# A two-layer graph kernel on eight cores: the first loads put into one queue in order of need, later item and x loads issued by GpSimd, feature groups made one or two units later

## The chip, the cores and the metric

The kernel runs on the 8 cores of one Trainium2 chip. Each core computes 1,250 of the 10,000 output rows, with no exchange between cores. The time is the device time in microseconds of the slowest core.

## The reference, cut to what matters

```
x    : 10000 x 128      adj : 10000 x 10000      item : 10000 x 128
h    = item @ W_item.T + b_item
x    = layernorm(x + relu(adj @ h + (x @ W_user.T + b_user)))
msg  = x @ W + B
w    = where(adj < 1, exp(-(1/adj - 1)**2 / 0.5), 0)
out  = layernorm(x + w @ msg)
```

Both layers need adj in float32. Every core needs the first layer for all 10,000 rows, since msg of all rows goes into its own 1,250 rows of the second layer; so each core reads all of adj (about 400 MB) once.

## The kernel before, in words

**Tiles, blocks, units.** The 10,000 nodes are cut into 79 tiles of up to 128 (`Plan`, L14 to L63): 69 of other cores' nodes and 10 of the core's own. The output rows of the first layer are cut into 9 blocks: 8 of 1,024 rows and one of 558; beside them stand the own 1,250 rows. A *unit* is one load of adj and the matmuls on it: for a block, two tiles (128 partitions x 2 x 1,024 elements, 1,024 KB; three tiles in the last block), for the own rows one tile (128 x 1,250). There are 436 units, and every loop over `x` in the engines' programs is a loop over them. Block 0 is units 0 to 45, with own units among them at 10, 17, 24, 31 and 38.

**What is done on a unit.** SP loads it into one of 7 buffers `raw` (L461; from unit 7 on it first waits for `multiplied`, the matmuls of the unit 7 back). ScalarE (ACT) rounds it to `high` (L610; 3 buffers, so it waits for the matmuls 3 units back). VectorE (DVE) makes `low = raw - high` (L773). TensorE (PE) does three sets of matmuls: `feat_high` x high (L823), `feat_low` x high (L827), `feat_high` x low (L832). In the first layer the stationary operand is h, as the pair `feat_high`, `feat_low`, kept in SBUF for all 79 tiles.

**Feature groups.** h is made while block 0 runs, in 20 groups of four tiles, in order of need (`self.groups`, L172 to L185). A group `o` passes six steps: its item columns are loaded into one of three buffers (L510: two in `y`, one in `x1_own`; from the fourth group on after the matmuls of group o-3, `feat_product`); PE multiplies them with W_item (`features`, L794 to L803, 8 weight loads and 8 matmuls in the records, L801); DVE adds the bias (`feature_bias`, L635); ACT rounds to `feat_high` (L539); DVE subtracts to `feat_low` (L642); PE may use it (the wait at L818, on the group of the unit's tiles). In which unit's turn a step stands is given in `place_stages`, as a distance before the first unit `x` that uses the group: load at x-9, matmuls at x-5, bias at x-2, both halves at x-1, none below 0. Groups 0 and 1 are multiplied ahead of the loop (L805), and group 0 is also finished there. The groups are first used at units 0, 2, 4, 6, 8, 10, 11, 13, 15, 17, 18, 20, 22, 25, 27, 29, 32, 34, 41, 43.

**Who issues which DMA.** SP issues the units and, at the end, the rereads of stored weights and the output. ACT issues everything else but for the weights: ahead of its loop W_item, three item groups, b_item, and four constants (L527 to L534), later in its loop the other 17 item groups (L510), nine loads of x (L518, L522) and the x of the own rows (L525). Each of the later ones has a wait on ACT ahead of it: for `feat_product` (L507), `y_ready` (L521, L524) or `feat_low_ready` (L517). GpSimd (POOL) makes an identity matrix, then stores 12 tiles of early weights (L497) and reloads 3 (L500), in their order of use.

**The second layer.** The weights of one tile go through six passes on DVE and ACT (mask, log, invert, square, exp; L768, L603, L599, L757 or L595, L590 or L587), placed 0 to 5 units after the own unit's turn. The matmuls on them are L867. After a block's end its sums go through relu, x, layernorm and the message product (L558, L686, L695 to L725, L890).

```
            put("x_load", self.block_end[b - 1] + 8, b)
        put("x_load", 6, 0)
...
            for stage, d in dict(item_load=9, features=5, feat_bias=2, feat_high=1, feat_low=1).items():
```

Of the kernel before, what the change touches and what calls it, by code (L numbers as in the profile page):

```python
# [9 lines left out]
class Plan:  # L10
# [108 lines left out]
    def place_stages(self):  # L119
# [11 lines left out]
        for u, (_, _, x) in enumerate(self.uses):  # L131
            for stage, d in dict(w_mask=0, w_log=2, w_invert=3, w_act_square=4, w_dve_square=3, w_exp=5).items():
                put(stage, x + d, u)

# [44 lines left out]
        self.groups_first = 2  # L179
        for stage, x in dict(feat_bias=1, feat_high=2, feat_low=2).items():  # L180
            put(stage, x, 1)
        for o, (x, _) in enumerate(order[2:], 2):
            for stage, d in dict(item_load=9, features=5, feat_bias=2, feat_high=1, feat_low=1).items():
                if stage != "item_load" or o >= 3:
                    put(stage, max(x - d, 0), o)  # L185
# [6 lines left out]
def two_graph_layers(nc, adj, x_t, item_t, w_item_t, w_user_t, w_msg, b_item, b_user, b_msg, out):  # L192
# [16 lines left out]
    assert pl.groups_first <= ITEMS  # L209
# [4 lines left out]
    with ctx:  # L214
# [74 lines left out]
        consts_loaded = sem("consts_loaded")  # L289
        items_loaded = [sem(f"items_loaded{i}") for i in range(ITEMS)]  # L290
# [164 lines left out]
        def _(sync):  # L455

            for x in range(UNITS):
                if x >= RAW:
                    sync.wait_ge(multiplied, x - RAW + 1)
# [26 lines left out]
        def _(pool):  # L486
# [6 lines left out]
            for u, (kind, t, _) in enumerate(pl.uses):  # L493
                slot, rows = u % WBUFS, TILE[t]
                if kind == "early":
                    pool.wait_ge(weighted, u + 1)
                    pool.dma_start(w_dram[pl.STORED.index(t), 0:rows, :], weights[slot][0:rows, :]).then_inc(weights_stored[slot], 16)  # L497
                elif kind == "reread":
                    wait_weights_free(pool, u)
                    pool.dma_start(weights[slot][0:rows, :], adj_of(pl.unit_of_own[t])).then_inc(weights_loaded[slot], 16)  # L500

        @block.scalar
        def _(act):
            nc.scalar.preload_act_table_set("natural_log_exp_and_others")
            def load_items(o):
                if o >= ITEMS:
                    act.wait_ge(feat_product, o - ITEMS + 1)  # L507
                cols = sum(TILE[t] for t in group(o))
                at = pl.TILE_AT[group(o)[0]]
                act.dma_start(item[o % ITEMS][:, 0:cols], item_t[:, at:at + cols]).then_inc(items_loaded[o % ITEMS], 16)  # L510

            def load_inputs(x):
                for o in pl.stage("item_load", x):
                    load_items(o)
                for b in pl.stage("x_load", x):
                    if b == LAST:
                        act.wait_ge(feat_low_ready, GROUPS)  # L517
                        act.dma_start(x_last, x_t[:, pl.BLOCK_AT[b]:pl.BLOCK_AT[b] + pl.WIDTH[b]]).then_inc(x_last_loaded, 16)  # L518
                    else:
                        if b > 0:  # L520
                            act.wait_ge(y_ready, 2 * b)  # L521
                        act.dma_start(x_blk[:, 0:WIDE], x_t[:, pl.BLOCK_AT[b]:pl.BLOCK_AT[b] + WIDE]).then_inc(x_loaded, 16)  # L522
                for _ in pl.stage("own_x_load", x):
                    act.wait_ge(y_ready, 2 * LAST)  # L524
                    act.dma_start(x_blk[:], x_t[:, pl.OTHERS:N]).then_inc(x_own_loaded, 16)  # L525

            act.dma_start(w_item_sb[:], w_item_t).then_inc(w_item_loaded, 16)  # L527
            for o in range(ITEMS):
                load_items(o)
# [261 lines left out]
        def _(pe):  # L791
# [13 lines left out]
            for o in range(pl.groups_first):  # L805
                features(o)
# [153 lines left out]
```

## Time and profile before

| | |
|---|---|
| device time, three runs | 1446.79, 1442.17, 1438.45 us (median 1442.17) |
| the profiled execution's own time | 1442.97 us |
| its span, slowest core (core 7) | 1441.2 us |
| spans of the cores 0 to 7 | 1418.4, 1401.3, 1403.1, 1411.9, 1402.5, 1415.9, 1429.0, 1441.2 us |
| PE, DVE, ACT, POOL busy on core 7 | 93%, 79%, 75%, 1% |
| DMA | 428.59 MB, mean 297 GB/s |
| chain that ended last, by engine | PE 69%, DMA 17%, DVE 6%, ACT 4%, issue 3% |

The span runs from the first to the last instruction of one core. A share is busy time over span. Matmuls are pipelined and the records have them overlap, so a PE at 93% isn't a PE at its peak. "DMA share" is the mean busy share of the core's 16 DMA engines. The chain is followed back from the last instruction, at each step to what released it.

### The profile page before, as it was taken

The numbers are of one execution on the slowest core, as the hardware profiler recorded it, in microseconds if no ns is written. First come the engines' busy times: TensorE is split into PE (matmuls) and PEld (weight loads), VectorE is DVE, ScalarE is ACT, GpSimd is POOL, SyncE is SP. The second block draws the span as 40 slices with busy tenths as digits, with TensorE's granted clock in tenths as the row PEclk, the third lists the DMA queues.
The fourth block names the chain that finished last, engine by engine and source line by source line (L and its number), as shares of the span: only waits on it lengthen the run. The fifth ranks groups of instructions, "written<-read, shape, count | busy, mean of one in ns | idle before, by whom it ended". The sixth has DMA issues, their size and how long they took to land.

```text
span 1441.2 us, 14945 instructions; the slowest of 8 cores (1401.3 to 1441.2 us)
## 1 busy us (share of the span) xinstructions
PE 1338.6 (93%) x5920; PEld 1038.0 (72%) x5920; DVE 1141.2 (79%) x998; ACT 1074.9 (75%) x796; POOL 9.0 (1%) x22
## 2 busy tenths in 40 slices
PE   2679889999999899999999899999999999999986
PEld 2558666776787678777877687767776777788873
DVE  1569767977897699878988799779987898798863
ACT  1457656877897688868888789878887898698831
POOL 0000000000000000000000000000000000000000
PEclk9999999999999999999999999999999999999999
DMA  8569999999999999999999999999999999997771
GB/s 249 204 222 294 292 291 328 325 329 272 325 344 296 293 308 337 328 279 332 331 335 300 309 330 342 328 292 334 341 336 277 331 347 331 296 323 247 238 240 39
DMA packets 72168, 428.59 MB, mean 297 GB/s; under 512 B 8113, under 2 KB 10387, under 8 KB 33443
## 3 DMA queue, kind: packets, MB, share of 16 engines
q1 hardware_dynamic: 64851, 408.03, 86.9%
q10 hardware_dynamic: 5184, 10.57, 2.6%
q0 software_dynamic: 2064, 9.04, 1.8%
q8 instruction: 47, 0.77, 0.2%
q14 instruction: 22, 0.18, 0.1%
HBM read 419.61 MB, written 8.00 MB: 297 GB/s over the span
## 4 chain that ended last, share of the span: by engine, by line
PE 69%; DMA 17%; DVE 6%; ACT 4%; issue 3%; ACTq 0%; DVEq 0%
PE stream L832 16%; PE stream L823 16%; PE stream L827 16%; DMA raw<-adj 15%; PE second_own L867 8%; DVE low L773 3%; ACT high L610 3%; PE first_own L832 2%; PE both_own L867 2%; PE first_own L827 2%; PE first_own L823 2%; DMA b_item_bc<-b_item 2%; DVE weights L768 1%; PE stream L846 1%; PE spare L890 1%
## 5 line engine op out<-in xcount | busy, mean ns | idle before, releaser
L773 DVE TENSOR_TENSOR low<-raw,high 128x2048 fp32r<-128x2048 f32 (+5 forms) x436 | 883.9, 2042 | 221.5 <-ACT high L610 220.8
L610 ACT ACTIVATE high<-raw 128x2048 fp32r<-128x2048 f32 (+5 forms) x436 | 744.2, 1713 | 264.0 <-DMA raw<-adj 178.5
L823 PE MATMUL stream<-high,feat_high 128*128 128x512 f32 (+5 forms) x1422 | 390.4, 396 | 52.3 <-ACT high L610 50.6
L832 PE MATMUL stream<-low,feat_high 128*128 128x512 f32 (+5 forms) x1422 | 375.8, 386 | 14.2 <-DVE low L773 13.8
L827 PE MATMUL stream<-high,feat_low 128*128 128x512 f32 (+5 forms) x1422 | 369.9, 382 | 0.0
L823 PEld LDWEIGHTS stream<-high,feat_high 128*128 128x128 f32 (+3 forms) x1422 | 255.2, 189 | 113.7 <-ACT high L610 68.0
L832 PEld LDWEIGHTS stream<-low,feat_high 128*128 128x128 f32 (+3 forms) x1422 | 256.5, 189 | 85.1 <-DVE low L773 38.1
L827 PEld LDWEIGHTS stream<-high,feat_low 128*128 128x128 f32 (+3 forms) x1422 | 261.5, 190 | 52.5
L867 PE MATMUL second_own<-weights,msg 128*128 128x512 f32 (+1 forms) x268 | 126.3, 594 | 0.0
L768 DVE SCALAR_TENSOR_TENSOR weights<-raw 128x1250 f32<-128x1250 f32 (+2 forms) x76 | 110.5, 1454 | 0.7 <-PE both_own L867 0.7
L599 ACT ACTIVATE weights<-weights 128x1250 f32<-128x1250 f32 (+2 forms) x79 | 97.5, 1234 | 4.9 <-PE second_own L801 4.9
L603 ACT ACTIVATE weights<-weights 128x1250 f32<-128x1250 f32 (+2 forms) x79 | 97.6, 1236 | 1.7 <-DVE weights L768 1.1
L867 PEld LDWEIGHTS second_own<-weights,msg 128*128 128x128 f32 (+1 forms) x268 | 47.0, 190 | 35.2 <-issue 32.0
L757 DVE SCALAR_TENSOR_TENSOR weights<-weights 128x1250 f32<-128x1250 f32 (+2 forms) x40 | 58.1, 1454 | 3.2 <-ACT weights L599 3.2
L832 PE MATMUL first_own<-low,feat_high 128*128 128x512 f32 (+3 forms) x158 | 51.8, 409 | 8.6 <-DVE low L773 8.5
L590 ACT ACTIVATE weights<-weights 128x1250 f32<-128x1250 f32 (+2 forms) x40 | 49.4, 1235 | 8.3 <-DVE weights L757 8.2
L823 PE MATMUL first_own<-high,feat_high 128*128 128x512 f32 (+3 forms) x158 | 52.4, 413 | 0.1
L827 PE MATMUL first_own<-high,feat_low 128*128 128x512 f32 (+3 forms) x158 | 50.1, 398 | 0.0
L867 PEld LDWEIGHTS both_own<-weights,msg 128*128 128x128 f32 (+1 forms) x134 | 25.5, 190 | 32.0 <-issue 32.0
L595 ACT ACTIVATE weights<-weights 128x1250 f32<-128x1250 f32 (+2 forms) x39 | 48.1, 1234 | 0.0
L587 ACT ACTIVATE weights<-weights 128x1250 f32<-128x1250 f32 (+2 forms) x39 | 48.1, 1233 | 0.0
L539 ACT ACTIVATE feat_high<-feat 128x512 fp32r<-128x512 f32 (+1 forms) x20 | 12.3, 617 | 40.2 <-DVE feat L635 30.4
(116 smaller groups left out, 557.8 us busy)
## 6 DMA issues: line engine op xcount, KB each, us to landing
raw<-adj SPq DMA_DIRECT2D x288, 1024.0 KB
raw<-adj SPq DMA_DIRECT2D x73, 625.0 KB
raw<-adj SPq DMA_DIRECT2D x24, 837.0 KB
raw<-adj SPq DMA_DIRECT2D x16, 896.0 KB
early_weights<-weights POOLq DMA_DIRECT2D x9, 625.0 KB, 10.3
raw<-early_weights SPq DMA_DIRECT2D x9, 625.0 KB
x_blk<-x_t ACTq DMA_DIRECT2D x8, 512.0 KB, 10.6
raw<-adj SPq DMA_DIRECT2D x8, 512.0 KB
```

What stands on the lines that cost most here:

```text
L587: nc.scalar.activation(w, w, ACT.Exp, scale=-2.0).then_inc(weighted, 1)
L590: nc.scalar.activation(w, w, ACT.Exp, bias=-2.0, scale=-2.0).then_inc(weighted, 1)
L599: nc.scalar.activation(w, w, ACT.Exp, scale=-1.0).then_inc(inverted, 1)
L603: nc.scalar.activation(w, w, ACT.Ln, bias=TINY).then_inc(logged, 1)
L610: nc.scalar.activation(high[x % HALVES][0:rows, 0:cols], raw[x % RAW][0:rows, 0:cols], ACT.Copy).then_inc(high_ready, 1)
L757: nc.vector.scalar_tensor_tensor(w, w, 2.0, w, ALU.subtract, ALU.mult).then_inc(dve_squared, 1)
L768: nc.vector.scalar_tensor_tensor(w, r, 1.0, r, ALU.is_lt, ALU.mult).then_inc(masked, 1)
L773: nc.vector.tensor_tensor(low[x % RAW][0:rows, 0:cols], raw[x % RAW][0:rows, 0:cols], f32(high[x % HALVES][0:rows, 0:cols]), ALU.subtract) ...
L823: nc.tensor.matmul(acc, feat_high[0:rows, t, :], move_high[0:rows, i * wide_all + at:i * wide_all + at + wide], start=starts and i == 0, s ...
L827: nc.tensor.matmul(acc, feat_low[0:rows, t, :], move_high[0:rows, i * wide_all + at:i * wide_all + at + wide], start=False, stop=False, sk ...
L832: last = nc.tensor.matmul(acc, feat_high[0:rows, t, :], move_low[0:rows, i * wide_all + at:i * wide_all + at + wide], start=False, stop=st ...
L867: last = nc.tensor.matmul(sums_own(2, j), message(t), w[0:TILE[t], at:at + wide], start=i == 0 and j < 2, stop=i == TILES - 1, skip_group_ ...
```

## The change

It touches four places.

- **The first loads** move from ACT's queue to SP's, ahead of and among the units: W_item, item group 0, b_item, unit 0, item group 1, unit 1, unit 2, item group 2, unit 3. The first three item groups get semaphores of their own.
- **The four constants** stay on ACT, in its turn of unit 2.
- **The later item loads, the loads of x, and the waits ahead of them** move to GpSimd, whose program becomes a loop over units: item loads, x loads, own x load, then the stores of early weights (at the turn in which ACT makes them) and the reloads (four units ahead of use). The waits are the same.
- **The feature groups:** the first group alone is multiplied ahead of PE's loop. Group 1 has its matmuls after unit 0, its bias at turn 2 and both halves at turn 3. From group 2 on the matmuls stand at x-5 but not before turn o-1 (so groups 2, 3, 4 at turns 1, 2, 3, one, one and none later than before), the bias at x-1 and both halves at x: one unit later than before.

```diff
         for u, (_, _, x) in enumerate(self.uses):
             for stage, d in dict(w_mask=0, w_log=2, w_invert=3, w_act_square=4, w_dve_square=3, w_exp=5).items():
                 put(stage, x + d, u)
+            if self.uses[u][0] == "reread":
+                put("w_reload", x - 4, u)
         message_at = {}
...
                 uses.setdefault(t // per_group, x)
         order = sorted((x, g) for g, x in uses.items())
         self.groups = [g for _, g in order]
-        self.groups_first = 2
-        for stage, x in dict(feat_bias=1, feat_high=2, feat_low=2).items():
-            put(stage, x, 1)
-        for o, (x, _) in enumerate(order[2:], 2):
-            for stage, d in dict(item_load=9, features=5, feat_bias=2, feat_high=1, feat_low=1).items():
-                if stage != "item_load" or o >= 3:
-                    put(stage, max(x - d, 0), o)
+        for o, (x, _) in enumerate(order[1:], 1):
+            if o == 1:
+                at = dict(features=0, feat_bias=2, feat_high=3, feat_low=3)
+            else:
+                at = dict(features=max(x - 5, o - 1), feat_bias=x - 1, feat_high=x, feat_low=x)
+            if o >= 3:
+                at["item_load"] = max(x - 9, 0)
+            for stage, where in at.items():
+                put(stage, where, o)
         self.LAST_X = 1 + max(x for _, x in self.at)
     def stage(self, name, x):
...
     RAW, HALVES, WBUFS, MSGS, ITEMS = 7, 3, 3, 16, 3
     SLOT = 2 * WIDE
     LAST = BLOCKS - 1
     w_dram = nc.dram_tensor("early_weights", (len(pl.STORED), P, OWN), F32, kind="Internal").ap()
...
         w_item_loaded = sem("w_item_loaded")
         b_item_loaded = sem("b_item_loaded")
         consts_loaded = sem("consts_loaded")
+        first_items_loaded = [sem(f"first_items_loaded{i}") for i in range(ITEMS)]
         items_loaded = [sem(f"items_loaded{i}") for i in range(ITEMS)]
         zeroed = sem("zeroed")
         ident_ready = sem("ident_ready")
...
         @block.sync
         def _(sync):
+            def load_items(o):
+                cols = sum(TILE[t] for t in group(o))
+                at = pl.TILE_AT[group(o)[0]]
+                sync.dma_start(item[o][:, 0:cols], item_t[:, at:at + cols]).then_inc(first_items_loaded[o], 16)
+
+            sync.dma_start(w_item_sb[:], w_item_t).then_inc(w_item_loaded, 16)
+            load_items(0)
+            sync.dma_start(b_item_bc[:], b_item.rearrange("(a d) -> a d", a=1).to_broadcast([P, D])).then_inc(b_item_loaded, 16)
             for x in range(UNITS):
+                if x == 1:
+                    load_items(1)
+                if x == 3:
+                    load_items(2)
                 if x >= RAW:
                     sync.wait_ge(multiplied, x - RAW + 1)
                 rows, cols = area(x)
...
             nc.gpsimd.affine_select(out=ident[:], in_=ident[:], compare_op=ALU.not_equal, fill=1.0, base=0,
                                     pattern=[[-1, P]], channel_multiplier=1).then_inc(ident_ready, 1)
-            for u, (kind, t, _) in enumerate(pl.uses):
-                slot, rows = u % WBUFS, TILE[t]
-                if kind == "early":
-                    pool.wait_ge(weighted, u + 1)
-                    pool.dma_start(w_dram[pl.STORED.index(t), 0:rows, :], weights[slot][0:rows, :]).then_inc(weights_stored[slot], 16)
-                elif kind == "reread":
-                    wait_weights_free(pool, u)
-                    pool.dma_start(weights[slot][0:rows, :], adj_of(pl.unit_of_own[t])).then_inc(weights_loaded[slot], 16)
-
-        @block.scalar
-        def _(act):
-            nc.scalar.preload_act_table_set("natural_log_exp_and_others")
             def load_items(o):
-                if o >= ITEMS:
-                    act.wait_ge(feat_product, o - ITEMS + 1)
+                pool.wait_ge(feat_product, o - ITEMS + 1)
                 cols = sum(TILE[t] for t in group(o))
                 at = pl.TILE_AT[group(o)[0]]
-                act.dma_start(item[o % ITEMS][:, 0:cols], item_t[:, at:at + cols]).then_inc(items_loaded[o % ITEMS], 16)
-
-            def load_inputs(x):
+                pool.dma_start(item[o % ITEMS][:, 0:cols], item_t[:, at:at + cols]).then_inc(items_loaded[o % ITEMS], 16)
+
+            for x in range(pl.LAST_X):
                 for o in pl.stage("item_load", x):
                     load_items(o)
                 for b in pl.stage("x_load", x):
                     if b == LAST:
-                        act.wait_ge(feat_low_ready, GROUPS)
-                        act.dma_start(x_last, x_t[:, pl.BLOCK_AT[b]:pl.BLOCK_AT[b] + pl.WIDTH[b]]).then_inc(x_last_loaded, 16)
+                        pool.wait_ge(feat_low_ready, GROUPS)
+                        pool.dma_start(x_last, x_t[:, pl.BLOCK_AT[b]:pl.BLOCK_AT[b] + pl.WIDTH[b]]).then_inc(x_last_loaded, 16)
                     else:
                         if b > 0:
-                            act.wait_ge(y_ready, 2 * b)
-                        act.dma_start(x_blk[:, 0:WIDE], x_t[:, pl.BLOCK_AT[b]:pl.BLOCK_AT[b] + WIDE]).then_inc(x_loaded, 16)
+                            pool.wait_ge(y_ready, 2 * b)
+                        pool.dma_start(x_blk[:, 0:WIDE], x_t[:, pl.BLOCK_AT[b]:pl.BLOCK_AT[b] + WIDE]).then_inc(x_loaded, 16)
                 for _ in pl.stage("own_x_load", x):
-                    act.wait_ge(y_ready, 2 * LAST)
-                    act.dma_start(x_blk[:], x_t[:, pl.OTHERS:N]).then_inc(x_own_loaded, 16)
-
-            act.dma_start(w_item_sb[:], w_item_t).then_inc(w_item_loaded, 16)
-            for o in range(ITEMS):
-                load_items(o)
-            act.dma_start(b_item_bc[:], b_item.rearrange("(a d) -> a d", a=1).to_broadcast([P, D])).then_inc(b_item_loaded, 16)
-            act.dma_start(w_user_sb[:], w_user_t).then_inc(consts_loaded, 16)
-            act.dma_start(w_msg_sb[:], w_msg).then_inc(consts_loaded, 16)
-            act.dma_start(b_msg_bc[:], b_msg.rearrange("(a d) -> a d", a=1).to_broadcast([P, D])).then_inc(consts_loaded, 16)
-            act.dma_start(b_user_col[:], b_user.rearrange("(d a) -> d a", a=1)).then_inc(consts_loaded, 16)
-
+                    pool.wait_ge(y_ready, 2 * LAST)
+                    pool.dma_start(x_blk[:], x_t[:, pl.OTHERS:N]).then_inc(x_own_loaded, 16)
+                for u in pl.stage("w_exp", x):
+                    t, slot = pl.uses[u][1], u % WBUFS
+                    if pl.uses[u][0] == "early":
+                        pool.wait_ge(weighted, u + 1)
+                        pool.dma_start(w_dram[pl.STORED.index(t), 0:TILE[t], :], weights[slot][0:TILE[t], :]).then_inc(weights_stored[slot], 16)
+                for u in pl.stage("w_reload", x):
+                    t, slot = pl.uses[u][1], u % WBUFS
+                    wait_weights_free(pool, u)
+                    pool.dma_start(weights[slot][0:TILE[t], :], adj_of(pl.unit_of_own[t])).then_inc(weights_loaded[slot], 16)
+
+        @block.scalar
+        def _(act):
+            nc.scalar.preload_act_table_set("natural_log_exp_and_others")
             def feature_high_half(o):
                 tiles = group(o)
                 act.wait_ge(feat_ready, o + 1)
...
             feature_high_half(0)
             for x in range(pl.LAST_X):
-                load_inputs(x)
+                if x == 2:
+                    act.dma_start(w_user_sb[:], w_user_t).then_inc(consts_loaded, 16)
+                    act.dma_start(w_msg_sb[:], w_msg).then_inc(consts_loaded, 16)
+                    act.dma_start(b_msg_bc[:], b_msg.rearrange("(a d) -> a d", a=1).to_broadcast([P, D])).then_inc(consts_loaded, 16)
+                    act.dma_start(b_user_col[:], b_user.rearrange("(d a) -> d a", a=1)).then_inc(consts_loaded, 16)
                 for o in pl.stage("feat_high", x):
                     feature_high_half(o)
...
             def features(o):
                 tiles = group(o)
-                pe.wait_ge(items_loaded[o % ITEMS], (o // ITEMS + 1) * 16)
+                if o < ITEMS:
+                    pe.wait_ge(first_items_loaded[o], 16)
+                else:
+                    pe.wait_ge(items_loaded[o % ITEMS], o // ITEMS * 16)
                 if o >= 2:
                     pe.wait_ge(feat_ready, o - 1)
                 for i, t in enumerate(tiles):
...
                                             w_item_sb[:], start=True, stop=True)
                 last.then_inc(feat_product, 1)
-            for o in range(pl.groups_first):
-                features(o)
+            features(0)
             group_of = {t: o for o in range(GROUPS) for t in group(o)}
             for x in range(pl.LAST_X):
```

## Rows read from the trace of the kernel before

**Rows 1.** The page: busy time of each engine, slowest core (core 7).
```profile
PE 1338.6 (93%) x5920; PEld 1038.0 (72%) x5920; DVE 1141.2 (79%) x998; ACT 1074.9 (75%) x796; POOL 9.0 (1%) x22
```

**Rows 2.** Windows, core 7: busy time (matmuls, operations), clock, DMA share, GB/s.
```profile
0.00:40.00 40.00, 10.45 (x38) 8.62 (x39) 4.86 (x9) 5.73 (x4) 0.83 (x7) 1.00 0.82 246
40.00:80.00 40.00, 29.68 (x136) 23.04 (x134) 22.61 (x17) 15.88 (x13) 0.00 (x0) 0.96 0.63 214
80.00:120.00 40.00, 30.64 (x142) 24.13 (x143) 31.73 (x25) 24.93 (x21) 0.65 (x1) 0.96 0.73 222
120.00:160.00 40.00, 39.54 (x195) 32.53 (x194) 35.26 (x26) 32.58 (x25) 1.13 (x2) 1.00 0.98 323
...
1000.00:1100.00 100.00, 98.73 (x426) 76.81 (x425) 82.19 (x67) 79.22 (x55) 0.53 (x1) 1.00 0.98 318
```

**Rows 3.** Waits of core 7 in the stretch from 200 to 400 us, the longest.
```profile
ACT high L610 <- DMA raw<-adj: 44.9, 36, 3.4
```

**Rows 4.** Windows of 2 us at the start of core 7, columns as in Rows 2.
```profile
0.00:2.00 2.00, 0.00 (x0) 0.00 (x0) 0.17 (x4) 1.26 (x1) 0.83 (x7) 1.00 0.07 8
2.00:4.00 2.00, 0.00 (x0) 0.00 (x0) 0.00 (x0) 0.03 (x1) 0.00 (x0) 1.00 0.79 205
```

**Rows 5.** Timeline of core 7 up to the first unit: start, us, instruction.
```profile
3.45 0.78 ACTq L530 DMA_DIRECT2D b_item_bc<-b_item  x1
...
13.16 2.04 PE L801 MATMUL spare<-w_item_sb,y 128*128 128x128 f32 x8 [13.16 <-DMA y<-item_t]
...
27.51 0.69 DVE L635 TENSOR_TENSOR feat<-spare,b_item_bc 128x512 f32<-128x512 f32 x1 [26.53 <-DMA b_item_bc<-b_item]
28.24 0.63 ACT L539 ACTIVATE feat_high<-feat 128x512 fp32r<-128x512 f32 x1 [26.21 <-DVE feat L635]
...
28.90 0.69 DVE L642 TENSOR_TENSOR feat_low<-feat,feat_high 128x512 fp32r<-128x512 f32 x1 [0.69 <-ACT feat_high L539]
29.33 1.91 ACT L610 ACTIVATE high<-raw 128x2048 fp32r<-128x2048 f32 x1 [0.47 <-issue]
```

**Rows 6.** Timeline of core 7: groups 2 and 10 (the first and last of nine in 71.29 us).
```profile
36.17 1.05 PE L801 MATMUL spare<-w_item_sb,x_own 128*128 128x128 f32 x8
37.26 0.33 ACTq L510 DMA_DIRECT2D x_own<-item_t  x1
37.64 1.91 ACT L610 ACTIVATE high<-raw 128x2048 fp32r<-128x2048 f32 x1 [6.40 <-PE spare L801]
39.58 2.29 DVE L773 TENSOR_TENSOR low<-raw,high 128x2048 fp32r<-128x2048 f32 x1 [5.42 <-ACT high L610]
...
107.46 1.05 PE L801 MATMUL spare<-w_item_sb,y 128*128 128x128 f32 x8
```

**Rows 7.** Waits of core 7 in the stretch from 30 to 120 us: total, times, longest.
```profile
ACT high L610 <- PE spare L801: 20.7, 4, 6.4
ACT feat_high L539 <- PE second_own L801: 9.8, 2, 4.9
ACT high L610 <- issue: 7.2, 2, 6.8
...
ACT weights L599 <- PE second_own L801: 4.9, 1, 4.9
```

**Rows 8.** DMA issues of the whole span: count, KB each, median us to landing.
```profile
y<-item_t ACTq DMA_DIRECT2D x12, 256.0 KB, 8.1
...
b_item_bc<-b_item ACTq DMA_DIRECT2D x1, 64.0 KB, 24.0
```

**Rows 9.** The line L497: duration of GpSimd's DMA instructions (min/median/max), and all landings.
```profile
L497 POOL DMA_DIRECT2D early_weights<-weights x12: 531/534/654, 106.7 to 1181.7; - x12
DMA to landing us min/median/max: 5.8/10.3/12.5
```

**Rows 10.** The line L558, core 7: first and last start of the relu on a block's sums.
```profile
L558 ACT ACTIVATE y<-stream,b_user_col x16: 665/675/685, 217.0 to 1272.3; 128x512 f32<-128x512 f32 x16
```

**Rows 11.** A window of core 0, columns as in Rows 2.
```profile
0.00:120.00 120.00, 73.08 (x290) 58.39 (x291) 55.76 (x47) 43.27 (x34) 1.49 (x8) 0.90 0.66 223
```

More of the change, by code:

```diff
@@ L208, in two_graph_layers @@
     LAST = BLOCKS - 1
-    assert pl.groups_first <= ITEMS
     w_dram = nc.dram_tensor("early_weights", (len(pl.STORED), P, OWN), F32, kind="Internal").ap()
```

## The prediction

> **What bounds the kernel now.** The page first: on the slowest core PE is busy 93% of 1441.2 us and DVE 79% [rows 1], which says little, as matmuls are pipelined. The windows say where the time is lost [rows 2]. From 120 us on the 16 DMA engines are busy 0.98 of the time and bring 318 to 323 GB/s, with PE nearly full beside them; ACT still waits for adj there, 36 times in 200 us [rows 3]. So the middle runs at the pace of the loads. The first 120 us don't: DMA shares of 0.82, 0.63 and 0.73, at 246, 214 and 222 GB/s, and PE busy 70.8 us of 120. That is the only long stretch where loads and PE are idle together, and the change is made there.
>
> Two causes can be seen. **The opening:** the first unit's `high` starts at 29.33 us. Group 0's product had started at 13.16, but its bias waited for b_item, a 64 KB load issued at 3.45 that landed 24.0 us later [rows 5, 8]; bias (0.69), high half (0.63), low half and `high` follow at once. **From 30 to 120 us:** ACT sits idle before `high` for 20.7 us with PE's feature product as releaser (after unit 0 for 6.40 us, [rows 6]), 7.2 us more ahead of "issue", and 9.8 and 4.9 us before other work with the same releaser [rows 7]: 42.6 us in all. ACT needs no product for these. Ahead of them in its program stands the load of the item group three further on, which waits for `feat_product`; the load's issue lies right between product and `high` (36.17 plus 1.05, then 37.26, then 37.64, [rows 6]). ACT then can't round ahead, PE stands until ACT and DVE have made the next unit, the 7 buffers stay full, and SP issues nothing. Nine groups take 71.29 us over 8 steps, 8.9 us a group [rows 6].
>
> **The change, part by part.**
>
> *First loads in SP's queue.* The first unit now waits for W_item, group 0, b_item (384 KB together) and unit 0 (1,024 KB). Data flow begins at about 2.3 us (0.07 of the first 2 us and 0.79 of the next were busy, [rows 4]); at the 246 GB/s of the first window [rows 2] 1.6 us for the 0.39 MB and 4.3 for 1.05 MB: 8.2 us. The product (2.04), bias and high half (1.3) [rows 5] fit beside the load of unit 0. Bounds for the first `high`: 8 us, if no landing latency counts, and 17, if group 0 lands no sooner than before (13.16 + 2.04 + 0.69 + 0.63 + 0.5). I take 10, near the lower end because nothing now shares the engines with these loads: 19 us earlier. Groups 1 and 2 queue behind units 0 and 2 and are multiplied after units 0 and 1; unit 0 takes 6.8 us from `high` to the next product (29.33 to 36.17, [rows 5, 6]), more than the 0.26 MB need.
>
> *Item and x loads on GpSimd.* ACT sheds the 42.6 us of waits, and 17 issues of 0.33 us [rows 6], which are not on the path. What stands behind these waits is now only GpSimd's queue: 12 stores, 3 reloads. Its own DMA instruction takes 0.53 us, landing 5.8 to 12.5 us [rows 9], against 8.1 for ACT's item loads [rows 8]. The load of group o can go when PE has done group o-3, and PE wants it 4 units later for groups 5 and 6, 5 to 7 later on: at 3.2 us a unit (12 matmuls and half a group's 8, of 195 in 39.54 us, [rows 2]) 13 us against about 10. Only group 4 has 3 units, just under 10 us, in the crowded opening: a wait of 0 to 14 us (b_item's 24.0 less 10), of which I take 2, from its nearest kin in [rows 8]. The stores of early weights ahead of an item load wait for ACT, at most three units ahead of PE, and the item behind is wanted 4 or more units after; covered. The x loads come 8 units after a block's end, 12 ahead of use: cost nothing. If this cover went, PE would wait in order and all units behind it with it; that is a rival below.
>
> *Four constants in ACT's turn of unit 2.* Four issues at b_item's 0.78 us [rows 5], 3 us in a turn where ACT has idle time; they are used at unit 20. 0 to 3 us; I take 0.
>
> *Groups later.* The work is the same: 0.69 bias, 0.63 high, 0.69 low [rows 5]. Group 1's low half stands after `low` of unit 2, so PE starts unit 2 up to 2.29 + 0.69 = 3 us late, once [rows 5, 6]. From group 2 on both halves come ahead of the unit's own `high`, which takes ACT 1.91 us, so PE, waiting for that, usually finds the low half done; product o waits for bias o-2, which for four or five groups now stands one turn behind it: at most 0.69 each. Together 0 to 6 us of PE time; I take 3, part of it hidden by PE being faster than the loads.
>
> **The sum.** The loads set it. By 120 us 27.3 MB have come (40 us at 246, 214 and 222 GB/s). By rate: 2.3 us start + 27.3 MB at 323 GB/s (84.5) = 86.8 us. By busy time: 0.82, 0.63 and 0.73 of 40 us are 87.2, over 0.98 is 89.0, plus 2.3 is 91.3 [rows 2, 4]. So 28.7 to 33.2 us are there; I take 31. Can PE follow? It did 316 matmuls by 120 us, and 195 in 39.54 us after that [rows 2]: 64 us, plus 10 for the start, 3 for the groups, some 5 while early matmuls take double (a group's 2.04 against 1.05, [rows 5, 6]): 82, under 89. And SP isn't held: seven units and 0.9 MB of the rest take until 28 us at the rate above, while unit 0's buffer is free at about 17. Holes that remain (group 4, group 1, slow first matmuls): 3 us of the 31, as buffers cover the rest. **Gain 28 us**: 1442.97 - 28 = 1415. From 120 us on DMA is already full, so nothing is given back and nothing more is won; the tail is untouched. The profiled execution is 0.8 us over the median of the runs, so the forecast against that median is **1414 us**.
>
> *Where a page speaks against it.* ACT waited 42.6 us, not for DMA issue but for `feat_product` [rows 7]. The Trainium skill (DMA: Bandwidth & Descriptors, "Issuing engines are not separate DMA queues") says that starting DMAs from several engines saves only the sequencer's time to initiate them. By that the move would be worth the 17 issues alone, under 6 us on an engine with slack, and the result would be rival 1, near the opening's gain; but the page speaks of the transfers, and the wait in front of the issue is a matter of this program's order.
>
> **Rivals.**
> 1. *The opening is won, the rest is not:* PE waits at each group, for its halves or for items. For it: both halves now come in the very turn that uses them, and item loads share engines with a full queue of units. Against: ACT has 0.63 us and DVE 1.4 us of work per group, and in the first 120 us ACT is idle for 73 us, DVE for 61 [rows 2]. The 19 us stay, part of the 12 us left goes: gain 12 to 20, time 1423 to 1431; say 1426. Chance 0.14.
> 2. *No measurable gain:* halves on the path of every group, 18 x (0.63 + 0.69) = 24 us back of 31: 1436. Chance 0.05. That the change doesn't take the wait off ACT at all is excluded by the diff.
> 3. *Slower:* GpSimd is late with its descriptors beside a DVE that is busy 79%, and items land late. One group per third of (landing + 1.05 + 0.5): that exceeds today's 8.9 us from a landing of 25 us on, and undoes the opening's 19 us as well from 28 us on (17 groups x 3.4/3 = 19). b_item shows that 24.0 happens, in the opening [rows 8]. At 34 us: 17 x (35.6/3 - 8.9) = 50, less 19: 1474. Against: landings of 5.8 to 12.5 us from GpSimd in the same kernel, and DMA instructions of at most 0.65 us [rows 9]. Chance 0.03.
> 4. *More than forecast:* the DMA share of the head is lower still on other cores (0.66 on core 0, [rows 11], against core 7's mean of 0.73): 0.98 less 0.66 of 120 us is 38 us. If the slowest core of a new run is such a one, 1406. Chance 0.10.
>
> The Trainium skill (SBUF — State Buffer, the box on the "DVE blocks DMA" trap) says that descriptors of GpSimd's DMAs are written by GpSimd, which a DVE instruction in a two-port mode locks out until its end. It is the mechanism of rival 3; with DVE's longest of 2.29 us per load it would add that much to a landing, which the 4 units cover, and the rows on GpSimd's DMAs show no such stretch [rows 9].
>
> **How the numbers follow.** Forecast (1408 to 1420) 0.68; rivals 0.14, 0.05, 0.03, 0.10. A measurement of this kernel can tell about 0.5%, 7 us, from no change. Faster by more: 0.68 + 0.14 + 0.10, less a little for the low end of rival 1: 0.91. Within 0.5%: 0.05 and that little: 0.06. Slower: 0.03. Range: 1404 (33 us by the sum, and some 4 us of run-to-run spread) to 1430 (only most of the opening).
>
> **What would show it.** Right: first `high` at 9 to 13 us on all cores; no wait of ACT with a feature product as releaser beyond 2 us; DMA share of at least 0.93 from 4 to 120 us and the 27.3 MB by 92 us; block 0's sums (at 217.0 us now, [rows 10]) some 30 us earlier, and the same distance kept to the end. Item landings from GpSimd of 8 to 13 us. Wrong: PE waiting at L801 for items for more than a few us in all, at L823 for `feat_low`, DMA share under 0.9 in the head, or a middle that becomes slower than 318 to 323 GB/s and eats the lead.

## The result, and the profile after

The changed kernel takes **1420.53 us** (median of 4 runs, 1417.27 to 1423.84) against 1443.1 us (1438.45 to 1446.79, 4 runs) of the kernel before on the same chip: ratio **0.9856, 95% interval 0.9812 to 0.9900**. That is 22.6 us less; the forecast was 28 less, and the time lies in its range. On a second chip the same kernel gave 0.9925 [0.9891, 0.9960], so 1.4% and 0.75% were both measured, and the gain is one of about one per cent. Ratios leave out executions in which the cores of one die ran at a lower clock and took longer, while medians take in all, so a ratio need not be that of its two medians.

The page of the profiled execution (1420.57 us; core 5 is the slowest):

```profile
span 1418.6 us, 14945 instructions; the slowest of 8 cores (1391.9 to 1418.6 us)
PE 1340.9 (95%) x5920; PEld 1040.5 (73%) x5920; DVE 1141.6 (80%) x998; ACT 1076.6 (76%) x796; POOL 23.6 (2%) x49
...
y<-item_t POOLq DMA_DIRECT2D x10, 256.0 KB, 10.4
b_item_bc<-b_item SPq DMA_DIRECT2D x1, 64.0 KB, 4.9
w_item_sb<-w_item_t SPq DMA_DIRECT2D x1, 64.0 KB, 1.8
b_user_col<-b_user ACTq DMA_DIRECT2D x1, 0.5 KB, 23.6
```

The busy shares have hardly moved from [rows 1]. The windows of core 5 show where the time went (columns as in [rows 2]: window, its length, busy us of PE, PE's weight load, DVE, ACT and POOL, granted clock, DMA share, GB/s):

```profile
0.00:40.00 40.00, 26.19 (x120) 20.99 (x120) 18.91 (x18) 16.52 (x12) 4.76 (x14) 1.00 0.90 277
40.00:80.00 40.00, 34.73 (x165) 26.61 (x165) 31.08 (x23) 24.43 (x19) 3.42 (x7) 1.00 1.00 306
80.00:120.00 40.00, 35.97 (x155) 26.87 (x156) 30.67 (x24) 27.30 (x23) 2.53 (x5) 0.96 0.97 305
120.00:160.00 40.00, 32.87 (x132) 24.55 (x130) 28.22 (x19) 25.97 (x19) 2.15 (x4) 0.91 0.99 286
1000.00:1100.00 100.00, 97.51 (x407) 74.34 (x406) 81.42 (x51) 78.85 (x55) 0.54 (x1) 1.00 0.96 310
```

Against [rows 2] the DMA share of the first three windows went from 0.82, 0.63 and 0.73 to 0.90, 1.00 and 0.97. The 27.3 MB that had come by 120 us have now come by 93: 40 us at 277 and 40 at 306 GB/s are 23.3 MB, and 4.0 MB more at 305 take 13 us. That is a lead of 27 us of core 5 over core 7 before. From 120 us on the loads are as full as before, and no faster.

The timeline of core 5 from the first product to unit 2 (start, duration, engine, line, operation, in brackets the idle time before it and its releaser):

```profile
4.93 2.05 PE L814 MATMUL spare<-w_item_sb,y 128*128 128x128 f32 x8 [4.93 <-DMA y<-item_t]
...
7.12 0.69 DVE L645 TENSOR_TENSOR feat<-spare,b_item_bc 128x512 f32<-128x512 f32 x1 [6.14 <-PE spare L814]
...
7.84 0.63 ACT L545 ACTIVATE feat_high<-feat 128x512 fp32r<-128x512 f32 x1 [5.82 <-DVE feat L645]
...
10.01 1.91 ACT L620 ACTIVATE high<-raw 128x2048 fp32r<-128x2048 f32 x1 [1.53 <-DMA raw<-adj]
...
16.55 1.05 PE L814 MATMUL second_own<-w_item_sb,y 128*128 128x128 f32 x8
...
17.92 0.55 POOL L513 DMA_DIRECT2D y<-item_t  x1 [9.92 <-PE second_own L814]
...
20.86 1.05 PE L814 MATMUL spare<-w_item_sb,x_own 128*128 128x128 f32 x8
...
22.61 0.69 DVE L652 TENSOR_TENSOR feat_low<-feat,feat_high 128x512 fp32r<-128x512 f32 x1
...
23.44 1.16 PE L835 MATMUL stream<-high,feat_high 128*128 128x512 f32 x4 [1.53 <-DVE feat_low L652]
```

The bias follows the product at once, and `high` waits for unit 0 alone. It starts at 10.01 us where it started at 29.33 on core 7 before [rows 5]; on the eight cores it starts between 9.94 and 12.52, and started between 25.2 and 29.3 before. At 17.92 it is POOL that has stood in the wait for the product (9.92 us) and issues the item load, where ACT stood before [rows 6]. Unit 2's first matmul waits 1.53 us for group 1's low half, the late group that the change brings with it.

ACT's waits on core 5 from 30 to 120 us (us in all, times, longest), where [rows 7] had product waits:

```profile
ACT high L620 <- DMA raw<-adj: 33.6, 17, 4.2
ACT feat_high L545 <- DVE feat L645: 1.8, 3, 0.8
```

No feature product is among the releasers. ACT now waits for adj: the head is paced by the loads, as the middle is.

The slowest core is another one than before, so the lead is better read core by core. All eight cores have the 27.3 MB between 91.7 and 94.5 us, where they had them between 111.3 and 121.9: a lead of 25.3 us in the mean (18.4 to 28.0; from windows of 20 us). When the relu on block 0's sums starts it is 21.1 us (9.7 to 28.7), at the last of them, of block 7, it is 9.9, and the spans are 9.1 us shorter in the mean (1406.3 against 1415.4). Core 1 shows it: first the line of that relu with its first and last start, then the middle, each before and after.

```profile
L558 ACT ACTIVATE y<-stream,b_user_col x16: 666/676/684, 206.1 to 1232.5; 128x512 f32<-128x512 f32 x16
L568 ACT ACTIVATE y<-stream,b_user_col x16: 665/675/682, 195.0 to 1238.6; 128x512 f32<-128x512 f32 x16
```

```profile
200.00:1300.00 1100.00, 1088.55 (x4821) 860.03 (x4821) 956.08 (x770) 918.11 (x667) 4.30 (x8) 1.00 0.97 326
200.00:1300.00 1100.00, 1081.08 (x4750) 844.34 (x4749) 942.43 (x761) 905.66 (x657) 8.57 (x16) 1.00 0.97 320
```

From 200 to 1300 us a core brought 324 GB/s before and 320 after, as a mean of the eight, with its DMA engines as busy (0.97 and 0.96). The one profiled execution makes the loss look larger than it is: the changed kernel's cores averaged 1406.3 us in it and 1397.9 to 1399.0 in its three others. On the second chip the cores averaged 1433.7 us before (23 executions) and 1422.9 after (12). So of the lead of 25 us the end keeps, as a mean over the cores, 9 in the two profiled executions, up to 17 with the three others, and 11 on the second chip.

### The profile page after: what moved, and what is told of

It reads as the page before. It is cut to its first block, busy times and chain, and to the rows that moved or that the text cites. A ratio compares the mean times of both kernels' runs of the same rounds, so it can differ in the third digit from the quotient of the medians.

```text
span 1418.6 us, 14945 instructions; the slowest of 8 cores (1391.9 to 1418.6 us)
## 1 busy us (share of the span) xinstructions
PE 1340.9 (95%) x5920; PEld 1040.5 (73%) x5920; DVE 1141.6 (80%) x998; ACT 1076.6 (76%) x796; POOL 23.6 (2%) x49
## 4 chain that ended last, share of the span: by engine, by line
PE 66%; DMA 22%; DVE 6%; ACT 4%; issue 3%; SPq 0%; DVEq 0%; ACTq 0%
DMA raw<-adj 22%; PE stream L844 15%; PE stream L835 15%; PE stream L839 15%; PE second_own L879 8%; DVE low L783 3%; ACT high L620 3%; PE first_own L844 2%; PE both_own L879 2%; PE first_own L839 2%; PE first_own L835 2%; DVE weights L778 1%; PE spare L902 1%; PE stream L858 1%; PE both_own L844 0%
## 5 line engine op out<-in xcount | busy, mean ns | idle before, releaser
L879 PE MATMUL both_own<-weights,msg 128*128 128x226 f32 (+1 forms) x134 | 36.5, 354 | 0.0
```

The source lines that it names most:

```text
L879: last = nc.tensor.matmul(sums_own(2, j), message(t), w[0:TILE[t], at:at + wide], start=i == 0 and j < 2, stop=i == TILES - 1, skip_group_ ...
```

## The experiments

All but the first three kernels of the third job do the reference's whole work. Ratios are to the kernel before, on the same chip, with the 95% interval; its medians were 1438.0, 1454.88 and 1443.28 us in the three jobs, each on a chip of its own. The changed kernel itself ran only in the second of them, and the one trace of the kernel before is from the first comparison, so where a time or a trace is set beside these from another job, chips are compared as well as kernels. Diffs are against the changed kernel; `...` is code shown in the change.

**One part alone (first job).** The opening alone: first loads in SP's queue, later item and x loads on ACT, groups at their old units.

```
-        for o, (x, _) in enumerate(order[1:], 1):     # groups back to their old units
+        self.groups_first = 2
...
-            def load_items(o):                        # POOL
-                pool.wait_ge(feat_product, o - ITEMS + 1)
...
+            def load_items(o):                        # ACT
+                act.wait_ge(feat_product, o - ITEMS + 1)
```

> Only the first loads go to SP's queue (with the four constants in ACT's turn of unit 2); the later item and x loads stay on ACT with their waits, the feature groups stand where they stood. My theory (two separate causes): the first unit's high starts at about 10 us, the ACT waits for feature products stay at some 40 us from 10 to 100 us, groups still take 8.9 us each; the 27.3 MB come about 19 us earlier than before, time 1423 to 1430. Rival (the opening is the whole effect): as fast as the changed kernel, 1417 to 1423, with ACT's waits turned into waits for adj.

Measured: 1434.86 us, **0.9975 [0.9947, 1.0003]**: 3 us, hardly told from nothing, and less than the 13 to 20 us that I expected. The timeline of its core 0, and then ACT's waits from 30 to 120 us:

```profile
13.66 2.08 PE L812 MATMUL second_own<-w_item_sb,y 128*128 128x128 f32 x8 [5.92 <-DMA y<-item_t]
...
16.16 1.91 ACT L618 ACTIVATE high<-raw 128x2048 fp32r<-128x2048 f32 x1 [6.29 <-PE second_own L812]
...
23.93 1.91 ACT L618 ACTIVATE high<-raw 128x2048 fp32r<-128x2048 f32 x1 [5.86 <-PE spare L812]
```

```profile
ACT high L618 <- PE spare L812: 17.5, 3, 7.6
...
ACT feat_high L530 <- issue: 7.5, 1, 7.5
ACT high L618 <- issue: 7.1, 1, 7.1
ACT weights L607 <- PE second_own L812: 4.9, 1, 4.9
ACT feat_high L530 <- PE second_own L812: 4.9, 1, 4.9
```

With group 1 still made ahead of unit 0, `high` starts at 16 us, 13 earlier than on this core before, and yet little is won: the waits for a product, 27.3 us in these lines, and the 14.6 under "issue" stand behind it, 41.9 us together where core 7 had 42.6 before [rows 7], and stop the loads. Core 0's windows have DMA shares of 0.92, 0.73 and 0.78, and the 27.3 MB come by 111 us.

The move alone: later item and x loads on POOL, first loads on ACT ahead of all, groups at their old units.

```
-            load_items(0)                             # SP
+            def first_items(o):                       # ACT
...
+            for o in range(ITEMS):
+                first_items(o)
```

> Only the later item and x loads go to GpSimd; the first loads stay on ACT, the feature groups where they stood. My theory: the first high starts at 25 to 29 us as before, but then no ACT wait for a feature product; PE runs at its pace of 3.2 us a unit on 7 full buffers, DMA idles only between 27 and 34 us and is full from then on, so the 27.3 MB come 18 to 22 us earlier: 1421 to 1428. Parts then don't add up (19 and 20 for 25), because each fills the same idle loads. Rival (parts add up): the move is worth what the opening leaves, about 6 us, 1435 to 1439.

Measured: 1412.98 us, **0.9823 [0.9769, 0.9877]**: the whole gain, and more than the 15 to 22 us that I expected. The windows of its core 4:

```profile
0.00:40.00 40.00, 13.56 (x57) 11.51 (x58) 10.82 (x14) 10.79 (x9) 2.63 (x10) 1.00 0.83 252
40.00:80.00 40.00, 40.00 (x207) 34.01 (x206) 38.87 (x29) 29.26 (x22) 5.39 (x10) 1.00 0.98 301
80.00:120.00 40.00, 36.02 (x172) 27.91 (x171) 30.37 (x24) 27.70 (x21) 2.73 (x5) 1.00 0.98 319
```

Its first `high` starts at 28.62 us, b_item landing as late as before, and still the 27.3 MB are there by 96 us: 24 of the 27 us of lead without any change to the opening. The seven buffers fill while ACT waits. Loads idle only between the last full buffer and the first one freed; from 30 to 40 us their share on core 4 is 0.65 and 0.66, that is 5 x (0.35 + 0.34) = 3.4 us (2.3 to 5.8 on the eight cores). PE, 100% busy from 40 to 80 us, then works off the full buffers.

Both moves with the groups at their old units:

> Both moves of loads, but the feature groups stand where they stood (groups 0 and 1 ahead of the loop, bias at x-2, halves at x-1). My theory: the shift costs or gives nothing that can be measured, 1417 to 1424, with PE waiting at the first product for item group 1 behind unit 0. Rival (the shift to the unit's own turn costs PE time at every group): 5 us or more faster than the changed kernel, 1411 to 1415. Rival (the shift is what gives the gain): slower than 1428.

Measured: 1419.63 us, 0.9888 [0.9853, 0.9922]. Nothing is added to the move by the opening.

Items one group later, so that POOL's wait for items bites if anything does:

```
-                pool.wait_ge(feat_product, o - ITEMS + 1)
+                pool.wait_ge(feat_product, o - ITEMS + 2)
```

> The changed kernel, but each item load on GpSimd waits for one product more (for group o-2, not o-3), so that it is issued one group, two units, later. My theory: a load then has 2 to 4 units (6.5 to 13 us) against a landing of 9 to 10.5, PE waits at the products of most groups, 1 to 4 us each, part of it hidden by the full buffers: 3 to 15 us slower than the changed kernel. Rival (the cover of items is wide): within 3 us of it.

Measured: 1422.31 us, 0.9893 [0.9857, 0.9929]. PE's waits for items on core 1, from 0 to 120 us:

```profile
PE spare L814 <- DMA y<-item_t: 6.6, 2, 5.0
PE second_own L814 <- DMA y<-item_t: 2.7, 2, 2.0
```

5.0 us of the 6.6 are the start. Some 4 us of waits are new, and they cost nothing that the intervals can tell. The loss that I expected did not come, and the rival's reading held: one group less of cover is still enough.

**What an earlier start is worth (second job).** The changed kernel once more, and the move alone once more:

> The changed kernel itself, beside the next three on one chip, so that differences of some 5 us can be told. Both theories: about 1420.

> The move of the later loads alone once more (first loads on ACT, groups where they stood). Theory A (the early start is worth nothing, since the 7 buffers fill in the same time either way, and costs nothing): 1417 to 1422, the 1413 of its first job was luck of the chip's state. Theory B (something of the early start makes the middle slower): again 5 to 8 us under the changed kernel.

Measured: 1439.52 us, 0.9925 [0.9891, 0.9960], and 1439.82 us, 0.9918 [0.9872, 0.9965]. They are equal, as theory A has it: the opening and the shift of the groups add nothing measurable. The move's better ratio in the first job did not come again beside the changed kernel.

The changed kernel with ACT held ahead of its first `high` until the seventh unit has landed and all buffers are full:

```
             feature_high_half(0)
+            wait_raw(act, RAW - 1)
```

> The changed kernel, but ACT waits ahead of the first high until unit 6 has landed, so that units start at about 25 us on full buffers; all queues as in the changed kernel. Theory A: the start of the units is worth nothing, within 3 us of the changed kernel, the 27.3 MB at 93 to 97 us. Theory B, if it is the start itself (full buffers, or cores out of step): 5 to 8 us faster than the changed kernel. Theory B, if it is the first loads' place in SP's queue: no faster. Rival (the prediction's term of 19 us for an earlier first unit holds): 12 to 15 us slower than the changed kernel.

Measured: 1449.97 us, 0.9994 [0.9959, 1.0029]. The timeline and the windows of its core 5:

```profile
34.53 1.91 ACT L621 ACTIVATE high<-raw 128x2048 fp32r<-128x2048 f32 x1 [24.02 <-DMA raw<-adj]
```

```profile
30.00:35.00 5.00, 0.00 (x0) 0.00 (x0) 0.00 (x0) 0.47 (x1) 0.00 (x0) 1.00 0.40 165
35.00:40.00 5.00, 3.50 (x8) 2.81 (x9) 3.52 (x2) 5.00 (x3) 0.00 (x0) 1.00 0.16 39
40.00:45.00 5.00, 5.00 (x26) 4.21 (x25) 3.54 (x3) 1.89 (x3) 0.55 (x1) 1.00 0.32 95
```

The first `high` starts at 31.9 to 34.5 us, 19.5 to 23.7 later than on the same cores of the changed kernel in this job, and the kernel loses 10.5 us against it. The loads idled 5 x (0.60 + 0.84 + 0.68) = 10.6 us in these three windows; from 30 to 50 us it is 9.7 to 10.8 on the eight cores. What the loads idle is what is lost, not what the first unit is late. My theory A, a loss within 3 us, failed: it had overlooked these idle loads. The loss is near the rival's 12 to 15, but not at its price of an earlier start. It is also kept: the 27.3 MB come 8.9 us after those of the changed kernel in this job (mean of the same cores), and 420 MB 7.4 us after. Against the kernel before, the medians are 5 us apart and the ratio shows none; the 16 us by which the 27.3 MB come ahead of the 120 us of [rows 2] compare two chips and show no loss by themselves.

First loads back on ACT, groups as in the change (same diff as for the move alone, without the groups):

> The changed kernel with its first loads back on ACT's queue, as in the kernel before; later loads on GpSimd, groups one or two units later. Theory A: as fast as the changed kernel. Theory B: as fast as the move alone, 1411 to 1416; then the shift of the groups is worth nothing either way.

Measured: 1441.03 us, 0.9958 [0.9912, 1.0003]: 1.5 us from the changed kernel's median of this job.

**Where the rest of the lead goes (third job).** Three kernels leave work out. The first leaves out the products of `feat_low` with `high` in blocks 1 to 8:

```
-                    for i, t in enumerate(tiles):
+                    for i, t in enumerate(tiles if not b else []):
```

> The changed kernel without the second of the three sets of matmuls (feat_low x high) in blocks 1 to 8; block 0, the own units and all loads as they are. If the loads alone set the pace of the middle, PE's third less work is worth little: 0.97 to 0.99 of the kernel before, as the changed kernel or up to 20 us under it. If PE sets the pace, some 200 us less (1,264 matmuls of 0.23 us): 0.84 to 0.88.

Measured: 1420.7 us, 0.9828 [0.9786, 0.9871]. Core 2 from 200 to 1300 us:

```profile
200.00:1300.00 1100.00, 909.64 (x3491) 626.20 (x3490) 927.74 (x746) 894.68 (x647) 8.57 (x16) 0.95 0.97 316
```

The changed kernel's core 5 has this line:

```profile
200.00:1300.00 1100.00, 1072.98 (x4670) 834.28 (x4669) 931.28 (x751) 899.50 (x649) 8.58 (x16) 1.00 0.96 318
```

PE has 3491 matmuls there against 4670; it is busy 83% of the stretch, and the time is that of the changed kernel on the first chip (by the ratios 0.9828 and 0.9856). The loads bring 316 and 318 GB/s.

The second loads, rounds and subtracts only half the columns of each unit in blocks 1 to 8; the matmuls all run, partly on what the buffers held:

```
+        def cut(x, cols):
+            return cols // 2 if pl.units[x][0] else cols
...
-                sync.dma_start(raw[x % RAW][0:rows, 0:cols], adj_of(x)).then_inc(raw_loaded[x % RAW], 16)
+                part = cut(x, cols)
+                sync.dma_start(raw[x % RAW][0:rows, 0:part], adj_of(x)[:, 0:part]).then_inc(raw_loaded[x % RAW], 16)
```

> The changed kernel with half of each unit loaded, rounded and subtracted in blocks 1 to 8, all matmuls as they are (on old data in the other half). This shows PE's own floor. My theory: PE is nearly full in the middle (1,088 of 1,100 us on the fastest cores), so only the waits for loads go, 20 to 50 us: 0.94 to 0.97 of the kernel before. Rival (the loads alone set the pace): far less, 0.85 or lower.

Measured: 1369.7 us, 0.9495 [0.9465, 0.9525]. Core 1 from 200 to 1300 us, and the spans of two cores:

```profile
200.00:1300.00 1100.00, 1100.00 (x4976) 880.00 (x4975) 670.56 (x798) 697.94 (x686) 9.63 (x18) 1.00 0.69 190
```

```profile
core 0: 1365.9 us, clock 0.993
...
core 7: 1362.8 us, clock 0.991
```

PE now is busy without a gap, and all cores end within 4.6 us (1362.8 to 1367.4) in this execution and within 11.2 to 13.1 in three others, where the changed kernel's ended 26.7 to 40.8 us apart. PE's floor lies some 50 us under the changed kernel, so PE alone isn't what ate the rest of the lead. The larger part of the difference between cores goes when the work on the loads is halved; ACT's and DVE's work is halved with them, so this run doesn't part the three.

The third cuts item loads to 32 of up to 512 columns from group 3 on (later features are made partly on old columns):

```
-                pool.dma_start(item[o % ITEMS][:, 0:cols], item_t[:, at:at + cols]).then_inc(...)
+                pool.dma_start(item[o % ITEMS][:, 0:32], item_t[:, at:at + 32]).then_inc(...)
```

> The changed kernel with only 32 of up to 512 columns of each item group loaded from group 3 on (h is then wrong for the rest): 3.9 MB less in the head, 13 us at 306 GB/s; all waits and matmuls stay. If the head is now bound by bytes: 8 to 13 us under the changed kernel, 0.975 to 0.983 of the kernel before. If by PE or by the landing of items: no more than 3 us under it.

Measured: 1408.4 us, 0.9747 [0.9709, 0.9785], so 12 us under the changed kernel's median of the first comparison, 16 by the ratios, and 10 under the next kernel's, which ran on the same chip. The expectation has 3.9 MB less; it is 4.1 by the windows (424.5 against 428.6), which at 306 GB/s are 13 us: the head is now bound by its bytes, and this kernel shows no cost of item loads beyond their bytes that the intervals could tell.

x loads back on ACT, item loads left on POOL (the two `for` loops over `x_load` and `own_x_load` moved back):

> The changed kernel with the loads of x (nine and the own one) back on ACT's queue with their waits, item loads on GpSimd. The kernels with x on GpSimd have so far given back some 10 us of the head's lead by the end. Theory A (the x loads have no part in it): as the changed kernel, 0.985 to 0.992. Theory B (they have): 0.975 to 0.982.

Measured: 1418.51 us, 0.9836 [0.9806, 0.9865]. The gain is there with the x loads on ACT, so it lies in the item loads and their wait. Whether the x loads have a part in what is given back is not decided: the interval reaches into the ranges of both theories, and the changed kernel did not run on this chip.

## Why the prediction was right, and where not

- **What bounds the kernel:** right. Of the first 120 us the idle time of the loads was the one thing to win, and the held start and the cut computation show the loads as the bound, in the head and in the middle. But 318 to 323 GB/s were two windows of core 7, and a full DMA share does not give one rate: the same core brought 278 from 160 to 200 us at a share of 0.98, and 319 from 200 to 1300.
- **The size:** 31 us of idle loads less 3 of holes were forecast, and 22.6 measured. The term of 31 was nearly met by 93 us: a lead of 27 between the slowest cores and 25.3 between the same ones, with 27.3 MB at 93 us against a forecast of 92 at the latest. The assumed 323 GB/s was 305 to 306 in the full windows. The missing term comes behind it, and "nothing is given back" is **the step that failed**: on the same cores 25.3 us of lead at 27.3 MB are 21.1 at block 0's sums, where 30 were forecast, 9.9 at block 7's and 9.1 in the spans (up to 17 with the other executions, 11 on the second chip). The time comes nearer the forecast than that because the slowest core, which sets it, gained 22.6 us from one span to the other (1441.2 to 1418.6), more than the mean of the cores. The prediction's own sign of being wrong, a middle that becomes slower and eats the lead, came in a small form: 320 GB/s against 324 at the same DMA share.
- **The range:** it was met on the first chip, and there is luck in that. The second chip's ratio of 0.9925 would be 1432 us, just above the range of 1404 to 1430.
- **The opening, "19 us earlier":** the event was forecast well (10 us taken, 9.94 to 12.52 measured; 19 us earlier on core 7's count, 16 in the mean of the cores), its worth was not. Rival 1 took these 19 us as won by themselves. They were worth 3 us (0 to 8 by the interval) where everything else was as before, and nothing measurable on top of the move, because seven buffers go on filling while the first unit is late. The sum itself went by the loads' idle time and was not hit by this; the split of 19 and 12 us was.
- **Item and x loads on GpSimd:** right, and more than I gave it: the whole gain, not 12 us of it. The 42.6 us of ACT's waits are gone. Landings were forecast at 8 to 13 us; the twelve DMAs of the item line took 7.6 to 15.4 us, median 10.0, and their instruction 0.54 us. The wait of 2 us for group 4's items was not seen: PE waits for items only at the start.
- **Issue by another engine:** the Trainium skill (DMA: Bandwidth & Descriptors, "Issuing engines are not separate DMA queues") counts only the issuing time as saved. The rate of full windows indeed did not rise: from 200 to 1300 us it is 320 GB/s now and was 324 before. The gain came from the wait ahead of the issue: the move alone has it all, and ACT waits for adj where it waited for products; no run parts the wait from the queue that the load is issued in. Rival 1, which that rule would have given, takes the opening as won, and alone the opening was worth 3 us. Its time, 1423 to 1431, is missed by only 2.5 us on the first chip.
- **Constants at unit 2:** taken at nothing, and nothing seen; b_user took 23.6 us to land and is used far later.
- **Groups later:** 3 us were taken. The wait for group 1's low half is 0.6 to 1.9 us, once on each core (up to 3 forecast), and the groups at their old units gave no measurable difference.
- **Rivals:** 2 and 3 did not come. The mechanism of 3, late items, was brought nearer by a load one group later, and that still cost nothing measurable. Nor did rival 4's 38 us.

**What stays open** is why part of a lead goes between the head and the end. It isn't PE alone, which has 50 us of room (half the loads) and with a third less work in the middle gave the same time. The x loads' queue is not decided. The loads set the pace, the cores differ by 27 us in it, and all eight are now at the same bytes within 2.8 us at 93 us, where they were 10.6 apart before; a tie between cores that load at the same time would fit, but that is argued and wasn't tested.

No kernel that does the whole work was shown to be faster than the changed one. The move alone is its equal on the one chip where both ran, and a smaller change.

## What to carry to other kernels

Look on each compute engine for a wait that stands ahead of a DMA's issue and not of the engine's own work: moved to an idle engine it gave all that this change gave. Price an earlier start by how long the bounding resource idles, not by how early the first unit begins; behind seven buffers, 22 us of delay cost 10. And try the parts alone before adding them up, as a head start can be lost again before the end. Compare the same cores before and after: the slowest core may be another one.

## What the runs showed of the hardware

- Place in a queue was worth more than time of issue for these small loads: b_item (64 KB) landed in 24.0 us from ACT's queue, behind W_item and three item groups and beside SP's units [rows 8], and in 4.9 from SP's own, ahead of the units; W_item, first in either queue, in 8.2 and 1.8. The four constants from ACT took 8.7 to 23.6 us.
- With whole loads the eight cores end 27 to 41 us apart in the same program; with half of the loads, and of the rounding and subtracting, 5 to 13 us apart.
- GpSimd's item loads, beside a DVE busy 47 to 78% of the windows in which they ran, kept to 0.54 us an instruction in the median; the line over 12 of the 17 (median and extremes of the instruction in ns, then the landings):

```profile
L513 POOL DMA_DIRECT2D y<-item_t x12: 536/537/704, 7.3 to 131.1; - x12
...
DMA to landing us min/median/max: 7.6/10.0/15.4
```
